# Scale column by one-row matmuls, variance ahead of the centring, a longer lead for slot 0's queries, and values' matmuls one step later, in a transformer block on eight cores

## The diff under test

1. The scale column `rcol`, which scales the values by the reciprocal deviation of each token, was written to DRAM and read back as a column by two DMAs (`RCOL`); now a unit `C` transposes it with eight matmuls of a one-partition row against a 1.0, and ScalarE copies it out (`CE`). The rotation of the first key no longer waits for the column.
2. `VAR` and `RST` stand ahead of the centring (`CN`), and `TAB` after its sixth operation; before, all three came after the centring.
3. `LEAD`: the units ahead of the first head reach to query unit 3 instead of 1, and in slot 0 the filling is spread over all steps but the last 12, instead of the last 7.
4. The matmuls with the values (`PV`) and what follows them in a step come after the scores and the filling of the next step.

```diff
@@ -24,6 +24,7 @@
 HC = DH // 128
 NCORE = 2 * B
 RING = 6
+LEAD = 3
 NPROB = 6
 NOP = 4
 
...
@@ -103,7 +104,7 @@
 Pair = namedtuple("Pair", "p kind g a")
 
 MMT = 0.2157
-COPY_SEM = {"X": "xe", "K": "rp", "Q": "rp", "V": "vv", "O": "oa"}
+COPY_SEM = {"X": "xe", "C": "ce", "K": "rp", "Q": "rp", "V": "vv", "O": "oa"}
 
 
 class Plan:
...
@@ -159,6 +160,8 @@
             for half in range(2):
                 unit("X", g, 0, half)
                 unit("X", g, 1, half)
+            if g < NS:
+                unit("C", g, 0, 0)
 
         def keys(g, pcs):
             for h in range(NKV):
@@ -176,6 +179,7 @@
 
         for i, b in enumerate((6, 7, 0, 1)):
             unit("X", 0, i % 2, i // 2, None, b)
+        unit("C", 0, 0, 0)
         kp = [piece("k", h) for h in range(NKV)]
         keys(0, kp)
         values(0)
...
@@ -428,20 +437,20 @@
                 self.push(tr + 4.0 * dk, ("ln", dk), one(dk))
             return
         gap = 1.1 if g < 2 else 2.0
+        self.add("VAR", g)
+        self.dve(t0, 2.3)
+        self.add("RST", g)
+        self.at_r[g] = self.act(self.tv, 2.3)
 
         def cn(dk):
             def fn():
                 self.add("CN", g, dk)
                 self.dve(0, 1.1)
+                if dk == 5:
+                    self.add("TAB", g)
+                    self.dve(self.at_r[g], 2.3)
                 if dk == DK - 1:
                     self.at_c[g] = self.tv
-                    self.add("VAR", g)
-                    self.dve(0, 2.3)
-                    self.add("RST", g)
-                    self.act(self.tv, 2.3)
-                    self.add("TAB", g)
-                    self.dve(self.ta, 2.3)
-                    self.add("RCOL", g)
             return fn
         for dk in range(DK):
             self.push(t0 + gap * dk, ("cn", g, dk), cn(dk))
...
@@ -526,6 +535,23 @@
 
         return sel
 
+    def values_of(self, n):
+        st = self.steps[n]
+        self.t = max(self.t, self.at_p[n])
+        self.add("PV", n)
+        self.t += sum(x[3] for x in st.tiles) / 512.0 * MMT
+        sel = None
+        if st.final:
+            sel = self.head_end(n)
+        if n == self.batches[st.batch][-1]:
+            if st.hd:
+                self.force(("sel", st.hd - 1))
+            self.add("SUM", st.batch)
+            self.t += 3 * MMT if st.masked else 1.2 * MMT
+        if st.final:
+            self.add("HL", st.hd)
+            self.push(self.dve(self.t, 1.5), ("sel", st.hd), sel)
+
     def run(self):
         self.pending = []
         self.t = self.ta = self.tv = self.tp = self.td = 0.0
...
@@ -570,12 +598,12 @@
         self.scores(0)
         for n in range(n0):
             st = self.steps[n]
-            if st.j != window:
-                window = st.j
+            if self.steps[max(n - 1, 0)].j != window:
+                window = self.steps[max(n - 1, 0)].j
                 self.limit = self.window_end[window]
             stop = ends[window]
             if window == 0:
-                stop -= 7
+                stop -= 3 * LEAD + 3
             if n + 1 < n0:
                 self.flush()
                 self.scores(n + 1)
@@ -584,21 +612,10 @@
             else:
                 quota = self.left()
             self.fill(min(quota, 24), n + 1 >= stop)
-            self.t = max(self.t, self.at_p[n])
-            self.add("PV", n)
-            self.t += sum(x[3] for x in st.tiles) / 512.0 * MMT
-            sel = None
-            if st.final:
-                sel = self.head_end(n)
-            if n == self.batches[st.batch][-1]:
-                if st.hd:
-                    self.force(("sel", st.hd - 1))
-                self.add("SUM", st.batch)
-                self.t += 3 * MMT if st.masked else 1.2 * MMT
-            if st.final:
-                self.add("HL", st.hd)
-                self.push(self.dve(self.t, 1.5), ("sel", st.hd), sel)
+            if n:
+                self.values_of(n - 1)
             self.flush()
+        self.values_of(n0 - 1)
         while self.pos < self.window_end[3]:
             self.fill(8, True)
         self.limit = self.window_end[4]
...
@@ -786,6 +801,8 @@
                             return ones, x[:, dk * 1024 + un.half * 512:dk * 1024 + un.half * 512 + 512]
                         s = dk % 4 if un.g else 2 * (dk % 2) + un.half
                         return ones, sq[:, s * 512:s * 512 + 512]
+                    if un.kind == "C":
+                        return t1[1][0:1, dk * 128:dk * 128 + 128], eps[0:1, 2:3]
                     if un.kind == "K":
                         return (wt[:, dk * 128:dk * 128 + 128],
                                 x[:, dk * 1024 + un.half * 512:dk * 1024 + un.half * 512 + 512])
@@ -817,6 +834,14 @@
                                 e.wait_ge(v_cn, DK * (un.g + 1))
                             if un.kind == "V":
                                 e.wait_ge(d_v, 16 * max(1, un.g))
+                            if un.kind == "C":
+                                e.wait_ge(a_st, un.g + 1)
+                                for m in range(8):
+                                    lhsT, rhs = part(un, m)
+                                    mm = e.matmul(ps[:, un.bank * 512 + m:un.bank * 512 + m + 1], lhsT, rhs,
+                                                  start=True, stop=True)
+                                mm.then_inc(t_un, 1)
+                                continue
                         for dk in range(first, end):
                             if un.kind == "X" and un.g == 0 and dk % 4 == 0 and un.a == 0:
                                 e.wait_ge(d_x[0][dk // 4], 64)
@@ -979,6 +1004,11 @@
                                 e.wait_ge(v_rm, all_pairs_before[un.u])
                         e.activation(t1[un.a][:, un.half * 512:un.half * 512 + 512], bank(un.bank),
                                      AF.Copy, scale=1.0 / D).then_inc(a_xe, 1)
+                    elif it[0] == "CE":
+                        un = units[it[1]]
+                        e.wait_ge(t_un, un.u + 1)
+                        e.activation(rcol[:, un.g * 8:un.g * 8 + 8], bank(un.bank)[:, 0:8],
+                                     AF.Copy).then_inc(a_ce, 1)
                     elif it[0] == "RST":
                         g = it[1]
                         e.wait_ge(v_var, g + 1)
@@ -989,7 +1019,7 @@
                         un = units[it[1]]
                         e.wait_ge(t_un, un.u + 1)
                         if un.a == 0:
-                            e.wait_ge(d_rc, 16 * (un.g + 1))
+                            e.wait_ge(a_ce, un.g + 1)
                             if un.g >= 2:
                                 e.wait_ge(t_un, q01 + 1)
                         e.activation(vT[un.g][:, un.a * 512:un.a * 512 + 512], bank(un.bank), AF.Copy,
@@ -1055,8 +1085,6 @@
                             e.wait_ge(v_rm, p - 1)
                         if un.num >= 2:
                             e.wait_ge(p_ad, un.num - 1)
-                        if un.kind == "K" and un.a == 0:
-                            e.wait_ge(d_rc, 16 * (un.g + 1))
                         b0 = un.bank * 512
                         if un.kind == "K" or un.g == 0:
                             shi, slo = s0[64:128, :], s0[0:64, :]
@@ -1198,14 +1226,6 @@
                             e.wait_ge(v_tb, g)
                         e.dma_start(out=cc[:, :], in_=dram["cs"][g, :, :]).then_inc(d_cs, 16)
                         e.dma_start(out=ss[:, :], in_=dram["sn"][g, :, :]).then_inc(d_cs, 16)
-                    elif it[0] == "RCOL":
-                        g = it[1]
-                        e.wait_ge(a_st, g + 1)
-                        e.dma_start(out=scr_r[g:g + 1, :], in_=t1[1][0:1, :]).then_inc(d_rw, 16)
-                        e.wait_ge(d_rw, 16 * (g + 1))
-                        e.dma_start(out=rcol[:, g * 8:g * 8 + 8],
-                                    in_=A(scr_r.tensor, g * 1024, [[1, 128], [128, 8]]),
-                                    allow_slow_non_contiguous=True).then_inc(d_rc, 16)
                     elif it[0] == "OLD":
                         o = it[1]
                         i = o % NOP
```

More of the change, by code:

```diff
@@ L64, in host_inputs @@
         ).reshape(DK * 4, 128, 16 * 128),
-        "eps": np.tile(np.array([[EPS_LN, EPS_RMS] + [0.0] * 6], np.float32), (128, 1)),
+        "eps": np.tile(np.array([[EPS_LN, EPS_RMS, 1.0] + [0.0] * 5], np.float32), (128, 1)),
     }
@@ L129, in make_units @@
     def make_units(self):
-        num = {"xe": 0, "rp": 0, "vv": 0, "oa": 0}
+        num = {"xe": 0, "ce": 0, "rp": 0, "vv": 0, "oa": 0}
         at_bank = {}
@@ L342, in unit_ready @@
                 r = 1e9
+        if un.kind == "C":
+            r = max(r, self.at_r.get(un.g, 1e9))
         if un.kind in "KQV":
@@ L375, in after_unit @@
                 self.group_stats(un.g)
+        elif un.kind == "C":
+            self.add("CE", u)
+            self.free[u] = self.act(t, 0.3)
         elif un.kind in "KQ":
@@ L464, in fill @@
```

(14 more changed lines are left out.)

## The program it belongs to

```python
def _layernorm(x, axis=-1, eps=1e-5):
    m = jnp.mean(x, axis=axis, keepdims=True)
    v = jnp.var(x, axis=axis, keepdims=True)
    return (x - m) / jnp.sqrt(v + eps)

# attention: 16 query heads, 4 key/value heads, head size 128
q = (x @ wq).reshape(b, t, N_HEAD, HEAD_DIM)
k = (x @ wk).reshape(b, t, N_KV_HEAD, HEAD_DIM)
v = (x @ wv).reshape(b, t, N_KV_HEAD, HEAD_DIM)
q = _rms_norm(_apply_rope(q, cos, sin))
k = _rms_norm(_apply_rope(k, cos, sin))
scores = jnp.einsum('bqhd,bkhd->bhqk', q, k) * scale       # k, v repeated for 4 query heads each
scores = jnp.where(causal, scores, MASK_VAL)
probs = jax.nn.softmax(scores.astype(jnp.float32), axis=-1)
y = jnp.einsum('bhqk,bkhd->bqhd', probs, v).reshape(b, t, N_EMBD)
return y @ wo

# feed-forward, hidden size 8192
gated = jax.nn.silu(x @ w_gate.T) * (x @ w_up.T)
return gated @ w_down.T

# the block
x = x + attention(_layernorm(x))
x = x + feed_forward(_layernorm(x))
```

## The kernel as it stood

| what | value |
|---|---|
| time, median of 3 (lowest to highest) | 4528.95 us (4522.13 to 5252.42) |
| the profiled execution: its time; its span on the slowest core | 4544.61 us; 4543.1 us |
| spans of the 8 cores | 4502.1 to 4543.1 us |
| mean granted clock of TensorE, by core | 0.955 to 0.968 |
| busy TensorE matmuls, of the span | 4198.6 us, 92% |
| busy VectorE / ScalarE / GpSimd | 919.9 / 1051.7 / 464.0 us |
| feed-forward matmuls (L1291, L1324), busy | 1770.5 and 887.0 us |
| chain that ended last, by engine | TensorE 59%, all else 0% |

### Its profile

How to read it: one execution, slowest core, us unless ns; L and a number is a source line. 1 busy time by engine, 2 the same in 40 slices (tenths; PEclk the granted TensorE clock), 3 DMA queues, 4 the chain that set the end, 5 groups by cost and what they waited for, 6 DMA issues and landing times.

```text
span 4543.1 us, 51988 instructions; the slowest of 8 cores (4502.1 to 4543.1 us)
## 1 busy us (share of the span) xinstructions
PE 4198.6 (92%) x19856; PEld 1819.7 (40%) x19856; DVE 919.9 (20%) x1478; ACT 1051.7 (23%) x1240; POOL 464.0 (10%) x707
## 2 busy tenths in 40 slices
PE   4686697998899988899999999999999999999999
PEld 1232242433343333344444444444444444444444
DVE  3344434431533142100000000003100000000000
ACT  2333335545556774000000000010000000000000
POOL 2121200220112000000000001100000000000000
PEclk7897688987999999999999999999999999999999
DMA  8021282384125206544444446755544444445664
GB/s 131 19 33 28 50 160 44 52 154 95 19 44 88 56 19 119 121 76 76 78 75 79 75 79 109 133 106 113 95 76 76 77 75 78 75 79 102 115 113 88
DMA packets 129091, 372.60 MB, mean 82 GB/s; under 512 B 17236, under 2 KB 25556, under 8 KB 128472
## 3 DMA queue, kind: packets, MB, share of 16 engines
q0 software_dynamic: 91504, 297.83, 40.8%
q1 hardware_dynamic: 37352, 71.45, 4.6%
HBM read 633.46 MB, written 33.57 MB: 147 GB/s over the span
## 4 chain that ended last, share of the span: by engine, by line
PE 59%; DVE 0%; issue 0%; DVEq 0%
PE ps L1291 39%; PE ps L1324 19%; PE ps L1302 0%; PE ps L1307 0%; DVE fop L1399 0%; DVEq L1398 0%; DVEq L1397 0%
## 5 line engine op out<-in xcount | busy, mean ns | idle before, releaser
L1291 PE MATMUL ps<-xa,fring 128*128 128x512 bf16 x8192 | 1770.5, 379 | 6.8 <-PEq L778 4.9
L1291 PEld LDWEIGHTS ps<-xa,fring 128*128 128x128 bf16 x8192 | 801.9, 98 | 975.4 <-issue 10.5
L1324 PE MATMUL ps<-gated,fring 128*128 128x512 bf16 x4096 | 887.0, 379 | 0.0
L928 ACT ACTIVATE probs<-ps 128x1024 bf16<-128x1024 f32 (+1 forms) x576 | 543.6, 950 | 556.1 <-PE ps L849 552.7
L1324 PEld LDWEIGHTS ps<-gated,fring 128*128 128x128 bf16 x4096 | 400.8, 98 | 483.3
L1348 ACT ACTIVATE sil<-ps 128x1024 f32<-128x1024 f32 x128 | 131.0, 1023 | 1609.0 <-PE ps L1291 1609.0
L1393 DVE TENSOR_TENSOR gated<-ps,sil 128x1024 bf16<-128x1024 f32 x128 | 156.8, 1225 | 1619.5 <-PE ps L1291 1619.5
L849 PE MATMUL ps<-qy,kT 128*128 128x512 bf16 (+7 forms) x1280 | 347.6, 364 | 67.3 <-DVE qy L1095 67.3
L878 PE MATMUL ps<-probs,vT 128*128 128x512 bf16 (+7 forms) x1280 | 341.2, 358 | 62.5 <-DVE probs L1017 29.5
L833 PE MATMUL ps<-xa,ring 128*128 128x512 bf16 x1152 | 296.4, 401 | 38.8 <-DVE t2a L1076 27.4
L833 PE MATMUL ps<-qy,ring 128*128 128x512 bf16 x1024 | 294.4, 408 | 13.0 <-DVE op L1101 13.0
(11 more groups left out here) (95 smaller groups left out, 1842.7 us busy)
## 6 DMA issues: line engine op xcount, KB each, us to landing
fring<-wg POOLq DMA_DIRECT2D x128, 512.0 KB, 6.1
fring<-wu POOLq DMA_DIRECT2D x128, 512.0 KB, 6.1
fring<-wd POOLq DMA_DIRECT2D x128, 512.0 KB, 7.0
ring<-wo POOLq DMA_DIRECT2D x64, 512.0 KB, 7.1
ring<-wq POOLq DMA_DIRECT2D x48, 512.0 KB, 5.8
op<-xo SPq DMA_DIRECT2D x64, 256.0 KB, 4.6
scr_o<-op SPq DMA_DIRECT2D x64, 256.0 KB, 6.4
fop<-scr_o SPq DMA_DIRECT2D x32, 512.0 KB, 6.3
```

The costliest lines, as they stand in the source:

```text
L928: e.activation(probs[st.n % NPROB][:, 0:st.ncol], ps[:, (k % 2) * 1024:(k % 2) * 1024 + st.ncol], AF.Exp, scale=SCALE).then_inc(a_ex, 1)
L1291: mm = e.matmul(bank(base + 2 * part + half), fring[f % RING][:, dk * 128:dk * 128 + 128], xa[:, dk * 1024 + half * 512:dk * 1024 + half * ...
L1324: mm = e.matmul(bank(base + half), fring[f % RING][:, c * 128:c * 128 + 128], gated[:, hc * 1024 + half * 512:hc * 1024 + half * 512 + 512 ...
```

## Forecast, written ahead of the run

TensorE was taken to bound the kernel, with gains only in its waits ahead of the feed-forward part: 50 + 20 + 35 + 16 - 8 = 113 us, plus 20 for the clock, so 4529 - 133, about 4396 us; range 4335 to 4465.

## Measured

New time over old: 0.9651, so faster.

The change makes the kernel 3.5% faster: the ratio to the kernel before is 0.9651, 95% interval 0.9614 to 0.9688. The changed kernel took 4363.8, 4364.3 and 4374.8 us, the kernel before 4522.1 and 4529.0 us. That is 161 us less by the medians (4525.5 and 4364.3 us).

What follows compares the result with a forecast made beforehand.

Steps and rivals of the forecast that it cites:

- What bounds the kernel: Whole kernel: TensorE, busy 4198.6 of 4543.1 us; the feed-forward part from about 1850 us on isn't touched.
- the plain sum: Waits ahead of the feed-forward part: separate gains added, 50 + 20 + 35 + 16 - 8 = 113 us, plus 20 us for the clock.
- Start, 27 - 11 = 16 us: First key rotation: 27 us won without the column's DMA, less about 6 and 5 us for later keys of groups 0 and 1.
- Lead, 70 us: Query chain: two more pairs of lead remove 50 of 67.3 us of scores' waits and 20 of 39.7 us of sums' waits.
- Delay, 35 us of 54: Values' matmuls: one step of delay covers most waits for exponentials and masks, 35 of 54 us.
- Steps without filling, -8 us: Last heads of slot 0: 12 steps without filler matmuls instead of 7, five more at 1.6 us each, 8 us lost.
- Clock, 20 us: Slot 0: fewer waits raise TensorE's granted clock (0.74 where waits are thick), winning 20 us.
- The rival, waits that only move since VectorE is shared, about 4500 us: Ropes, masks, multiplies share VectorE; clock stays lower; only the keys' wait is won. Chance of a time within 2%: 0.21.

## Afterwards

### Why the prediction was right in its direction and small in its size

**Main cause.** In slot 0 TensorE no longer stops twice per head for the chain that scales the next queries. On core 0 the sums' wait for the squares fell there from 27.8 to 4.6 us and the scores' wait for their queries from 63.6 to 1.9 us. The stretch went from 294.0 to 191.8 us (medians over cores 0 to 3), 102 of some 163 us; idle TensorE went from 98.7 to 34.6 us and the granted clock from 0.80 to 0.90 (core 0). With the lead back at one pair, and the values' matmuls still delayed, the stretch is 226.0 us; with the longer lead and no delay it is 188.9 us, and with neither 294.8 us (the column's and the variance's changes stay in all three). So the lead alone is enough there, and the delay alone would have been two thirds of it.

**What bounds the kernel: right.** The feed-forward part is unchanged at 2674 us, and all the gain is ahead of it.

**The step that failed is the plain sum, a price of its own for each part.** The prediction gave the lead the waits for the query chain and the delay the waits for masks and exponentials, and added. In its terms the start (the column and the order of the variance) was worth 16 us, the lead 82, if the clock and the steps without filling are counted with it (70 + 20 - 8), the delay 35. Put in one after the other, the start's parts brought 43 us (4524.4 to 4481.8 us), the lead after it 97 us (4384.7 us), and the delay last 20 us (4364.3 us). Put in ahead of the lead, the delay brought 97 us and the lead 21. So in slot 0 the two remove the same idle time, and the second finds most of it gone. That both together came to 118 us, where the prediction's terms make 117, is luck: counted so, it had 15 us too few for the lead and 15 too many for the delay behind it. What the total fell short by, counted in this order, is the start's term.

**Start, 27 - 11 = 16 us: too small.** Alone it brought 43 us; taken out of the changed kernel it costs 23 us (4387.7 us in place of 4364.3), with a start of 295.5 us in place of 267.6. The two terms were read rightly: the wait of 27 us for the first rotation is gone, and the later centring costs what was said, as group 0's centring ends about 6 us later, and group 1's keys begin 24.0 us after the last sum instead of 19.2 (3.5 of the 24.0 us are the one-row matmuls). But between the end of the first centring and the last sum before the second, core 0 won 35 us and not 27 (119.9 to 84.8 us): the sums' wait there shrank from 6.2 to 1.8 us as well, and the same 313 matmul records took 76.4 us in place of 80.0, at a clock of 0.95 in place of 0.84. That is the start's 27 us in place of 16. The rest of the 43 us that it won alone is mostly 13 us in slots 1 to 3, whose cause stays open. And it isn't the one-row matmuls that win it: with the column by the two DMAs, issued before the centring, the kernel took 4362.7 us.

**Lead, 70 us: the waits went, another came.** The prediction took 50 of 67.3 us of the scores' wait and 20 of 39.7 us of the sums' wait as gone; with everything 65.4 and 26.1 us went. What its sum left out is that the copy of the last head's output, `yc`, then holds the next head up in slot 0: 2.4 us of wait without lead and delay, 24.1 us with the lead alone, 17.5 with everything (core 0). The two pairs ahead of the first head make the start longer by 13 us (255.0 to 268.2 with the lead alone), but that work has left slot 0.

**Delay, 35 us of 54: the waits went, the time less.** Over all slots, masks and exponentials went from 54.0 to 7.6 us. Taking the delay out of the changed kernel costs 20 us: slots 1 to 3 grow by 28 us together and slot 0 shrinks by 3. In slots 1 to 3 of core 0 the delay took 36 us of those waits away (42.4 to 6.3 us), but the wait for `yc` rose from 6.8 to 16.3 us, and the scores wait 9.5 us for exponentials. A new head's first matmul with the values waits for a copy that, by the order of the list, now stands behind the next step's masks on VectorE, and that also waits for the last head's multiply (which of the two costs more was not tried).

**Steps without filling, -8 us: wrong sign.** With seven such steps instead of twelve the kernel took 4380.1 us, 16 us more, and in slot 0 the scores' wait for their queries was 17.7 us in place of 1.9. The prediction counted the bare steps at the end and not that the filling comes sooner, which is what keeps the pairs ahead.

**Clock, 20 us: about right.** With the start's parts alone and with the delay added, slot 0 has the same matmuls (949 and 952 records on core 0), so that their busy time can be compared: 196.2 us at a clock of 0.80, 175.8 us at 0.90. That is 20.4 us by the clock alone. The Trainium skill, "TensorE: Matmul & The Clock Gate", section "HAM oscillation — how this bites in real kernels", describes a kernel that is throttled again at every wait between short bursts of matmuls. The trace agrees: 0.80 with the 63.6 and 27.5 us of these waits, 0.90 where 40.4 and 1.5 us of them are left. The waits of the page's kernel are for DMA, these for other engines.

**The rival, waits that only move since VectorE is shared, about 4500 us:** it came true in the small, as `yc` shows (7.0 to 39.8 us over all slots), and didn't outweigh the rest.

### What to carry to other kernels

Before two remedies are added up, ask of each wait whether both would remove it; try one alone, for the second may be worth a fifth of its price. In an engine that runs in program order, work that waits for nothing belongs between a producer and the consumer at the end of a long chain over other engines, whether it is an earlier producer or a later consumer of something else; and filling put in early, which keeps the producers ahead, can be worth more than filling spread evenly. A transfer that a critical chain needs can be issued earlier instead of being replaced.

### What the runs showed of the hardware

The two DMAs of the column (4 KB out and back) took 26.0 us from issue to the rotation that waited for them while the core's DMA engines were full (share 1.04 between 40 and 80 us), 26.4 us when issued 18 us earlier into the same load, and 3.6 us in group 1 (203.8 to 207.5 us), where the share had been 0.00 in the 40 us ahead. The two rows are the kernel before's, VectorE, groups 0 and 1:

```profile
90.44 0.69 DVE L1074 TENSOR_TENSOR t1a<-ps,cc 128x512 f32<-128x512 f32 x1 [22.69 <-DMA rcol<-scr_r]
...
207.46 0.69 DVE L1074 TENSOR_TENSOR t1a<-ps,cc 128x512 f32<-128x512 f32 x1 [1.18 <-DMA rcol<-scr_r]
```

The Trainium skill, "DMA: Bandwidth & Descriptors", section "Issuing engines are not separate DMA queues", says that transfers started by different engines interleave on the same 16 DMA engines. The trace agrees: the column's were issued by SyncE, the loads by GpSimd, and the column issued earlier was there at 72.9 us while the loads went on (share 1.06 between 40 and 80 us).

The eight one-row fp32 matmuls of one column appear as sixteen records and took 3.54 us, after a wait, at a granted clock of 0.50, the lower level of 1.2 GHz (timeline of the kernel after, TensorE):

```profile
155.10 3.54 PE L841 MATMUL ps<-eps_s,t1b 1*128 1x1 f32 x16 [5.96 <-ACT t1b L1017]
```
